# Restacking attention operands through DRAM, with extra products ahead of nine fills

## What was changed

Queries and keys (and, in the second attention, the normalised output) are written from their halves to a scratch tensor in DRAM, each half twice, so that a stack can be read back as one block of 48 rows: ten writes and eight reads an image. The columns of the weights are permuted on the way in to fit. The second attention's halves are now formed after a transposition in float32, not before one in float16. `fh` and `fl` are rings of three. `keep_dense` multiplies weights by weights into a buffer about to be filled; it is called before the transposes XT, PT and FT and before the first product of each value sum. All four job lists are new.

```diff
+XR, HALVES, IMAGES, PROBS, AHEAD = 3, 3, 6, 4, 3
 PE_ORDER = (
-    "siv5:5 ats3:3 atv4:3 DSp:6 rm4:2 V:2 rm1:2 XT:1 atv2:3 rm0:2 ats0:3 atv3:3 ats1:3 rm5:2 SS:4 rm3:2 "
-    "atv5:3 rm2:2 sis2:5 sis3:5 atv0:3 FT:6 MT:2 atv1:3 sis0:5 siv2:5 QK:1 siv3:5 DAp:3 FN:6 sis1:5 PT:3 "
-    "sis4:4 tok sis5:4 PR:3 ats2:2 siv0:5 siv1:5 siv4:4 ats4:2 ats5:2")
+    "ats1:3 atv4:3 ats2:3 atv5:3 rm3:2 rm0:2 V:2 DSp:6 sis4:5 SS:4 XT:1 atv0:3 ats3:3 atv1:3 rm1:2 atv2:3 "
+    "rm2:2 sis5:5 sis2:5 atv3:3 FT:6 rm5:2 rm4:2 siv4:5 DAp:3 QK:1 MT:2 sis3:5 FN:6 siv5:5 PT:3 sis0:4 tok "
+    "sis1:4 PR:3 siv2:5 ats4:2 siv3:5 ats5:2 siv0:4 ats0:2 siv1:4")
 SP_ORDER = (
-    "dsn:5 dmx:3 dqh:2 dql:2 stp:7 ldx:-2")
+    "rqk:2 ldx:-2 wsh:4 wsl:4 rsn:4 wqh:1 wql:1 dmx:2 stp:6")
...
+            def write(dst, tile, done):
+                rows, parts = dst.shape[0], dst.shape[2]
+                for part in range(parts):
+                    src = tile[rows * part:rows * part + rows, :, :].rearrange("p a n -> p (a n)")
+                    sp.dma_start(dst[:, :, part, :], src.unsqueeze(1).broadcast_to([rows, 2, src.shape[1]]))\
+                      .then_inc(done, 16)
+            def read(tile, x, src, done):
+                sp.dma_start(tile[SLOT * x:SLOT * x + 3 * HD, :, :].rearrange("p g n -> p (g n)"), src)\
+                  .then_inc(done, 16)
...
+                elif s == "wsh":
+                    sp.wait_ge(hi_T["S"], m + 1)
+                    write(sn_d[i][:, 1:3], sh[m % HALVES], sn_out[m % HALVES])
+                elif s == "wsl":
                     banks.wait_freed(sp, ("SS", m))
+                    write(sn_d[i][:, 0:4:3], sl[m % HALVES], sn_out[m % HALVES])
+                elif s == "rsn":
+                    sp.wait_ge(sn_out[m % HALVES], 96 * (m // HALVES + 1))
+                    rows = sn_d[i].rearrange("(x r) k g n -> x k r (g n)", x=2)
+                    for x in range(2):
+                        read(lT[i], x, rows[x, 1:4], sn_in[i])
+                        read(rT[i], x, rows[x, 0:3], sn_in[i])
...
+            def keep_dense(b):
+                pe.matmul(b[:, :], wt[:, 0, 0, 0:128], wt[:, 0, 0:4, 0:128], start=True, stop=True)
             def transposed(job, i):
                 b = bank[banks.slot(job)]
+                keep_dense(b)
...
                 if kt == 0:
                     pvr.wait_free(pe, sums)
+                    keep_dense(pv[b])
                 probr.wait_full(pe, job)
```

More of the change, by code:

```diff
@@ L40 @@
 KFF = FF // 128
-XR, IMAGES, PROBS, AHEAD = 3, 6, 4, 3
+XR, HALVES, IMAGES, PROBS, AHEAD = 3, 3, 6, 4, 3
 PE_ORDER = (
[3 rows of a table removed]
[3 rows of a table added]
 ACT_ORDER = (
-    "XH:1 SE:4 atp1:3 atp2:3 si2:5 si3:5 FH:6 atp0:3 si0:5 ME:2 QH:1 sip1:5 si1:5 PH:3 si4:4 si5:4 PSQ:3 "
-    "at2:2 sip0:5 at4:2 at5:2 sip2:4 at3:2 XN SH:3 VE:1 at0:2 at1:2")
+    "VE:2 atp2:3 si4:5 SH:4 XH:1 at3:3 atp0:3 si5:5 si2:5 atp1:3 FH:6 QH:1 ME:2 si3:5 PH:3 sip2:5 si0:4 si1:4 "
+    "PSQ:3 at4:2 sip1:5 at5:2 at0:2 at1:2 at2:2 sip0:4 XN")
 DVE_ORDER = (
-    "rx3:2 rx2:2 XL:1 sm2:5 sm3:5 FL:6 sm0:5 QL:1 DA:3 FO:6 sm1:5 PL:3 sm4:4 H BN sm5:4 VR:3 RS:3 SNM:3 DS:5 "
-    "rx4:1 rx1:1 rx0:1 SL:3 rx5:1")
+    "sm3:6 PL:4 sm0:5 H:1 sm1:5 BN:1 VR:4 RS:4 rx3:2 rx0:2 SNM:4 DS:6 sm4:5 SL:4 rx1:2 rx2:2 XL:1 sm5:5 sm2:5 "
+    "rx5:2 rx4:2 FL:6 DA:3 QL:1 FO:6")
 SP_ORDER = (
-    "dsn:5 dmx:3 dqh:2 dql:2 stp:7 ldx:-2")
+    "rqk:2 ldx:-2 wsh:4 wsl:4 rsn:4 wqh:1 wql:1 dmx:2 stp:6")
 class Ring:
@@ L132, in attention_phase @@
         wq = sb("wq", [DC + 1, 2, 2, 3 * D], F16)
-        wp32 = sb("wp32", [DC + 1, 2, D])
-        wp = sb("wp", [DC + 1, 2, 2, D], F16)
+        wp32 = sb("wp32", [DC + 1, 2, 2 * D])
+        wp = sb("wp", [DC + 1, 2, 2, 2 * D], F16)
         base = sb("base", [TR, 2, D])
@@ L148, in attention_phase @@
         tl = [sb(f"tl{i}", [DC + 1, 2, SEQ], F16) for i in range(IMAGES)]
-        fh = [sb(f"fh{i}", [128, 3, SP], F16) for i in range(IMAGES)]
-        fl = [sb(f"fl{i}", [128, 3, SP], F16) for i in range(IMAGES)]
+        fh = [sb(f"fh{k}", [128, 3, SP], F16) for k in range(HALVES)]
+        fl = [sb(f"fl{k}", [128, 3, SP], F16) for k in range(HALVES)]
+        sh = [sb(f"sh{k}", [DC, 2, SP], F16) for k in range(HALVES)]
+        sl = [sb(f"sl{k}", [DC, 2, SP], F16) for k in range(HALVES)]
+        qk_d = [nc.dram_tensor(f"qk_scratch{i}", (SLOT, 4, 2, 3 * SP), F16, kind="Internal").ap() for i in range(IMAGES)]
+        sn_d = [nc.dram_tensor(f"sn_scratch{i}", (2 * HD, 4, 3, 2 * SP), F16, kind="Internal").ap() for i in range(IMAGES)]
         lT = [sb(f"lT{i}", [128, NG, SP], F16) for i in range(IMAGES)]
@@ L155, in attention_phase @@
         mxT = [sb(f"mxT{i}", [HEADS, SP], F16) for i in range(IMAGES)]
-        st = [sb(f"st{i}", [TR, 2, HEADS, QUAD], F16) for i in range(IMAGES)]
         va = [sb(f"va{i}", [TR, 2, HEADS, QUAD]) for i in range(IMAGES)]
@@ L184, in attention_phase @@
         x_split = sem("x_split")
-        hi_T = {n: sem(f"hi_T_{n}") for n in ("X", "P", "F")}
+        hi_T = {n: sem(f"hi_T_{n}") for n in ("X", "P", "F", "S")}
         rstd_done = sem("rstd_done_a")
@@ L192, in attention_phase @@
         sn_done = sem("sn_done")
-        hi_sn = sem("hi_sn")
-        lo_sn = sem("lo_sn")
+        qk_out = [sem(f"qk_out{k}") for k in range(HALVES)]
+        sn_out = [sem(f"sn_out{k}") for k in range(HALVES)]
         exp_done = [sem(f"exp_done{k}") for k in range(PROBS)]
@@ L238, in xT_view @@
             return b[0:DC, 0:2 * SEQ].rearrange("p (c n) -> p c n", c=2)
-        def stack_view(b):
-            return b[:, :].bitcast(F16)[:, 0:3 * SP].rearrange("p (g n) -> p g n", g=3)
         def qk_view(k):
@@ L266, in _ @@
                     sp.dma_start(rT[i][row:row + 1, :, :], ones[:, :, :]).then_inc(ones_in, 16)
-            def restack(dst, row, i, src, block, rows, groups_at, done):
-                sp.dma_start(dst[i][row:row + rows, groups_at, 0:SEQ],
-                             src[i][block:block + rows, :, 0:SEQ]).then_inc(done[i], 16)
+            def write(dst, tile, done):
[7 more added lines that the diff above has]
+                  .then_inc(done, 16)
             def do(s, m, i, job):
@@ L276, in do @@
                     sp.dma_start(xt[m % XR][:, :, :], xT[m, :, :, :]).then_inc(x_in[m % XR], 16)
-                elif s == "dqh":
+                elif s == "wqh":
                     sp.wait_ge(hi_qk, m + 1)
[L279 to L285, removed]
-                    scores.wait_freed(sp, ("QK", m))
[L287 to L290, removed]
+                    write(qk_d[i][:, 1:3], fh[m % HALVES], qk_out[m % HALVES])
+                elif s == "wql":
+                    scores.wait_freed(sp, ("QK", m))
+                    write(qk_d[i][:, 0:4:3], fl[m % HALVES], qk_out[m % HALVES])
+                elif s == "rqk":
+                    sp.wait_ge(qk_out[m % HALVES], 64 * (m // HALVES + 1))
+                    rows = qk_d[i].rearrange("(w x r) k b n -> w x k r (b n)", w=2, x=2)
+                    for x in range(2):
+                        read(lT[i], x, rows[0, x, 1:4], restacked[i])
+                        read(rT[i], x, rows[1, x, 0:3], restacked[i])
                 elif s == "dmx":
@@ L296, in do @@
                                      mxT[i][NG * x:NG * x + NG, 0:SEQ]).then_inc(max_in[i], 16)
-                elif s == "dsn":
+                elif s == "wsh":
+                    sp.wait_ge(hi_T["S"], m + 1)
+                    write(sn_d[i][:, 1:3], sh[m % HALVES], sn_out[m % HALVES])
+                elif s == "wsl":
                     banks.wait_freed(sp, ("SS", m))
[L299 to L304, removed]
+                    write(sn_d[i][:, 0:4:3], sl[m % HALVES], sn_out[m % HALVES])
+                elif s == "rsn":
+                    sp.wait_ge(sn_out[m % HALVES], 96 * (m // HALVES + 1))
+                    rows = sn_d[i].rearrange("(x r) k g n -> x k r (g n)", x=2)
+                    for x in range(2):
+                        read(lT[i], x, rows[x, 1:4], sn_in[i])
+                        read(rT[i], x, rows[x, 0:3], sn_in[i])
                 elif s == "stp":
@@ L320, in _ @@
                 pool.memset(va[i][:, :, :, :], 0.0)
+            for half in (*fh, *fl, *sh, *sl):
+                pool.memset(half[:, :, SP - 1:SP], 0.0)
             pool.memset(zrow[:, :], 0.0).then_inc(consts_done, 1)
@@ L437, in do @@
                 elif s[:-1] == "rm":
-                    pe.wait_ge(restacked[i], 384 * (m // IMAGES + 1))
+                    pe.wait_ge(restacked[i], 64 * (m // IMAGES + 1))
                     four_heads(job, lT[i], rT[i], 3 * HD)
@@ L453, in do @@
                 elif s[:-1] == "sis":
-                    pe.wait_ge(sn_in[i], 256 * (m // IMAGES + 1))
+                    pe.wait_ge(sn_in[i], 64 * (m // IMAGES + 1))
                     four_heads(job, rT[i], lT[i], 3 * HD)
@@ L472, in do @@
                     banks.wait_free(pe, job)
-                    pe.wait_ge(lo_sn, m + 1)
```

(45 more changed lines are left out.)

## The program it belongs to

```python
q, k, v = heads(layernorm(h) @ qkv_w.T + qkv_b)          # 12 heads of 16
out  = softmax(q @ k.T * 16 ** -0.5) @ v
out  = out @ proj_w.T + proj_b
s    = out / max(norm_by_head(out), 1e-12)
sim  = s @ s.T * 10
out2 = softmax(where(sim < 0, -inf, sim)) @ v
h    = h + (out2 @ proj_w.T + proj_b)
h    = h + experts(layernorm(h))                          # untouched by the change
```

## Baseline

| | |
|---|---|
| time, median of 3 runs (lowest, highest) | 3722.48 us (3715.35, 3724.2) |
| the profiled execution's own time, its span | 3737.37 us, 3735.4 us |
| TensorE busy, share of the span | 2976.3 us, 80% |
| VectorE busy | 2080.1 us, 56% |
| ScalarE busy | 1625.2 us, 44% |
| mean granted TensorE clock | 0.737 |
| DMA bytes | 224.19 MB, mean 60 GB/s |

### One profiled run, no edit

One profiled execution on the slowest core, in us unless ns is written; L12 is line 12 of the kernel. 1 busy time (PEld: TensorE's weight loads), 2 busy tenths in 40 slices (PEclk: granted clock), 3 DMA queues, 4 the chain that ended last, 5 costly groups with the idle time before them and its releaser, 6 DMA issues. The chain is left out here.

```text
span 3735.4 us, 69847 instructions
## 1 busy us (share of the span) xinstructions
PE 2976.3 (80%) x25566; PEld 1936.1 (52%) x25566; DVE 2080.1 (56%) x4698; ACT 1625.2 (44%) x2834; POOL 830.2 (22%) x568
## 2 busy tenths in 40 slices
PE   2688788787887887887888878878477775999997
PEld 1455555454555554554555555545244443666665
DVE  2355555555555555555555555555477764555554
ACT  1244444444444444444444444444466552444443
POOL 2010000100100100100001001000044463666666
PEclk8666666666666666666666666665599897999999
DMA  1111211111111111111111111111344424555554
GB/s 56 40 39 41 48 41 41 46 42 41 47 42 42 46 42 48 41 41 47 42 41 46 43 43 44 42 29 26 106 147 155 138 96 117 81 80 84 80 80 49
DMA packets 296082, 224.19 MB, mean 60 GB/s; under 512 B 202982, under 2 KB 274349, under 8 KB 294430
## 3 DMA queue, kind: packets, MB, share of 16 engines
q1 hardware_dynamic: 253326, 176.71, 18.0%
q0 software_dynamic: 42432, 43.02, 7.6%
HBM read 98.43 MB, written 66.75 MB: 44 GB/s over the span
## 5 line engine op out<-in xcount | busy, mean ns | idle before, releaser
L539 ACT ACTIVATE probs<-score 99x788 f32<-99x788 f32 x768 | 627.9, 828 | 628.0 <-PE score L379 619.3
L639 DVE TENSOR_REDUCE mx<-score 99x4 f16<-99x788 f32 x384 | 374.9, 977 | 576.9 <-PE score L379 576.9
L328 POOL CAST xh<-xt 128x1182 f16<-128x1182 f32 x64 | 75.9, 1186 | 2163.6 <-DMA xt<-in_xT 2126.1
L394 PE MATMUL pv<-probs,va 99*32 99x197 f32 x6144 | 554.9, 458 | 1.4 <-DVE probs L673 1.3
L379 PE MATMUL score<-rT,lT 48*99 48x197 f16 x1536 | 218.1, 382 | 403.9 <-DMA rT<-fl 401.6
L673 DVE SCALAR_TENSOR_TENSOR probs<-score,probs 99x788 f32<-99x788 f32 x384 | 373.6, 974 | 152.3 <-ACT probs L539 150.2
L1372 POOL DMA_INDIRECT out<-ysb,xg x228 | 388.1, 1702 | 224.6 <-DMA out<-ysb,xg 126.3
L379 PE MATMUL score<-lT,rT 48*99 48x197 f16 (+1 forms) x3072 | 356.8, 318 | 74.9 <-DVE mx L639 45.3
L746 PE MATMUL GU_ro<-xsT_ro,wi 128*128 128x512 f16 x1710 | 389.5, 381 | 1.3 <-ACT xsT_ro L797 1.3
L379 PEld LDWEIGHTS score<-rT,lT 48*99 48x99 f16 x1536 | 104.6, 182 | 522.2 <-DMA rT<-fl 415.8
L379 PEld LDWEIGHTS score<-lT,rT 48*99 48x99 f16 (+1 forms) x3072 | 177.9, 151 | 280.1 <-issue 236.2
(11 more groups left out here) (172 smaller groups left out, 5426.5 us busy)
## 6 DMA issues: line engine op xcount, KB each, us to landing
xt<-in_xT SPq DMA_DIRECT2D x64, 591.0 KB, 3.9
xg<-dispatched SPq DMA_DIRECT2D x57, 402.0 KB, 3.1
wi<-in_w_in SPq DMA_DIRECT2D x9, 1920.0 KB, 8.3
lT<-fh SPq DMA_DIRECT2D x768, 18.5 KB, 1.9
rT<-fh SPq DMA_DIRECT2D x768, 18.5 KB, 1.9
acc<-h_scratch SPq DMA_DIRECT2D x25, 384.0 KB, 3.8
out<-acc SPq DMA_DIRECT2D x25, 384.0 KB, 2.9
lT<-fh SPq DMA_DIRECT2D x256, 36.9 KB, 2.0
```

The lines of the kernel that those rows point to most:

```text
L394: last = pe.matmul(pv[b][QUAD * q:QUAD * (q + 1), 0:SEQ], va[i][:, kt, 4 * gp + q, :], probs[k][:, j, gg * SEQ:(gg + 1) * SEQ], start=(kt ...
L539: ins = act.activation(probs[probr.slot(job)][:, :, :], score_view(scores.slot(score_job)), ACT.Exp, scale=ATT_SCALE if s[:2] == "at" else ...
L639: scores.freed(dve.tensor_reduce(dst, score_view(scores.slot(src)) .rearrange("p j (g n) -> p j g n", g=2), AX.X, ALU.max, negate=True), src)
```

## Timing with the edit

The edit saved 9.4% of the run time.

The changed kernel takes 3371.72 us (3364.72 to 3380.9) against 3722.95 us before; the ratio is 0.9062 with a 95% interval of 0.9035 to 0.9089. The saving of 351 us lies in the attention stage alone: in the two profiled executions the first transpose of the experts starts at 2311.6 us of the span where it started at 2679.3, 367.7 us earlier, and from there to the end it is 1054.3 us (3365.9 - 2311.6) against 1056.1 (3735.4 - 2679.3).

The account below looks back on a forecast made before the run. TensorE was taken to pace the attention stage at 40.0 us an image; 40.0 - 6.3 - 8.5 + 2.1 = 27.3, plus 2.3 of waits, about 29.6, saving 666 us, near 3,060; forecast 3,090 us, range 2,960 to 3,450.

Parts of the forecast that it names:

- the wait is the thing to remove: Attention stage: TensorE's one wait an image for restacked operands, 6.3 us, costs twice, since the clock falls after it.
- The sum's own way out: Attention stage: if the clock still falls for much of an image, products cost double, little of 8.5 us returns: 3,400-3,550 us.
- whose wait it was: Attention stage, TensorE: the first score matmul of the second attention waits for restacked operands, 6.3 us an image.
- the wait should go: 6.3 us: Attention stage: the second attention's reads come nearly a cycle before use, so its 6.3 us wait an image goes.
- the clock: TensorE in attention: without the stop the clock mostly holds, 21.5 us at half clock become 13.0, saving 8.5 us an image.
- the forecast's terms: Attention stage, an image: 40.0 - 6.3 (wait) - 8.5 (clock) + 2.1 (products) = 27.3 us, before 2.3 us of new waits.
- The nine added products: TensorE in attention: three before transposes, six before value sums, at 0.23 us each, add 2.1 us an image.
- the added waits for VectorE: Attention stage: VectorE's 22.6 us an image comes close to TensorE's time, so 2.3 us of new waits were added.

## Looking back

### Why the direction held and the saving came out at half

**The main cause of the gain** is the shorter wait of TensorE for the restacked queries and keys. Before, one queue issued 24 narrow copies an image at 0.64 us each, 16 us in a row, and TensorE stood 6.3 us an image (401.6 us in all) for the last of them; in the changed kernel it stands 2.8 us (180.4 us). Leaving out 8 of the 24 copies in the kernel before, and changing nothing else in its loop, cut that wait to 106.3 us and the time to 3344.3 us from 3729.75, which is as much as the whole change brought.

The saving has two parts: idle time of TensorE, and the time it is busy, which falls when the clock is higher. Both can be read from 500 to 2000 us of each trace, in us an image, with the images counted by their query and key products (to about half an image):

| kernel | images | us an image | TensorE busy | TensorE idle | mean clock |
|---|---|---|---|---|---|
| before | 38 | 39.5 | 32.1 | 7.4 | 0.66 |
| changed | 45 | 33.3 | 29.3 | 4.0 | 0.86 |
| changed, without the nine products | 46 | 32.6 | 28.3 | 4.3 | 0.80 |
| before, with the nine products | 38 | 39.5 | 34.6 | 4.9 | 0.67 |
| before, with 8 of 24 copies left out | 45 | 33.3 | 30.1 | 3.2 | 0.72 |
| changed, with reads as one block | 48 | 31.3 | 28.6 | 2.6 | 0.87 |

Of the 6.2 us that the change saves, 3.4 are idle time and 2.8 busy time, the nine products already paid. Fewer copies alone saved the same 6.2 us as 4.2 of idle and 2.0 of busy time.

**Right: the wait is the thing to remove, and the way is fewer and larger transfers.** The forecast rested on it, and the direction held. The time of 3371.72 us lies in the stated range of 2,960 to 3,450, but 282 us above the 3,090 that was forecast. The sum's own way out, a clock that still falls for much of an image and 3,400 to 3,550 us, came nearer, 28 us off.

**Wrong: whose wait it was.** The forecast gave it to the scores of the second attention and argued that their reads now come nearly a cycle early. The trace shows the row maxima of the first attention there: the names in a row put the moving operand first, the value projection follows the waiting products in both traces, and the copy that was waited for reads a tile that only the queries and keys use. That the direction held in spite of this is in part luck: the change merged the copies of both attentions. Nor do the second attention's reads come a cycle early: two of its score jobs stand in the same cycle of the job list as the reads (`rsn:4`, `sis0:4`, `sis1:4`), and TensorE waited for them 7 times in 1000 us, 6.5 us in all. The operands of the row maxima are still read shortly before use, so the step "the wait should go: 6.3 us" failed: 2.8 us stayed. They stayed because each of the four reads takes its 48 rows from DRAM as 3 groups of 16 and runs at a DMA share of 0.17 to 0.20. With the same bytes read as one block of 48 rows the wait for DMA was gone, and the kernel took 3190.99 us.

**Mis-sized: the clock.** The forecast turned 21.5 us of work at half clock into 13.0, an image at 29.6 us, near 3,060 us in all. Measured is 33.3 us an image, of which TensorE is busy 29.3 (878.74 / 30); the forecast's terms leave 32.3 - 8.5 + 2.1 = 25.9 us of work. So 3.4 of the missing 3.7 us are work, and the rest is waits: 4.0 us an image against 3.7 forecast (2.3 new ones, and 1.4 that were there). Without the added products the busy time fell from 32.1 to 28.3 us, 3.8 us where 8.5 were forecast. The mean clock of the stage rose from 0.67 to 0.86, not to 1.00, since short stops were still followed by stretches at half clock, though not every one: behind 1.7 us without work at 1017.6, TensorE was busy for all of 6 us, and the clock stood at 0.50, while a stop of 1.15 us that ended at 1007.46 was followed by 10 us at full clock. What decides between the two isn't shown. The Trainium skill, "TensorE: Matmul & The Clock Gate", Part 1, says that the throttled state is the default and that activity releases it. The rows agree that the clock falls behind stops and comes back in work, but busy time alone didn't bring it back soon: before the change TensorE was busy for 21.5 of 23 us at 0.50.

**The nine added products cost more than they return.** They were put at 2.1 us an image, from a product of the experts at 0.23 us, and thought to be a detail. In the attention stage the six before value sums hold TensorE for 0.31 us each at full clock and 0.48 at half, the three before transposes for 0.23 and 0.42, so nine take 2.6 to 4.1 us. The changed kernel without them took 3313.29 us, 58 us or 0.9 us an image less than with them, although its clock was lower (0.79 against 0.86). Put alone into the kernel before, they changed the clock from 0.67 to 0.68 and the time by a ratio of 1.0068. They filled part of the wait that was there, and the 24 us at half clock behind it remained.

**Not needed: the added waits for VectorE.** The forecast added 2.3 us for them. In the changed kernel all waits but the one for the row maxima's reads come to some 1.5 us an image (33.3 - 29.3 = 4.0 of idle time, less 74.4 us over 30 images, 2.5, for those reads), about the 1.4 us of before. More of them appear only in the run with block reads, where TensorE waits for VectorE.

**Open.** The job lists changed together with the route through DRAM, and no run separates the two. Something in the change beside the shorter wait and the products seems to raise the clock: the changed kernel without the products has more idle time than the kernel before with fewer copies (4.3 against 3.2 us an image), and yet a higher clock (0.80 against 0.72) and 1.8 us less busy time.

### What to carry to other kernels

When an engine waits for the last of many small copies, count the copies and multiply by the issue time of one before thinking of bandwidth: here 24 x 0.64 us = 15.4 us of issuing ended in a wait of 6.3 us, at a mean DMA share of 0.18. When copies are merged into larger ones, look at the DMA share while they run, since a large read whose outer dimension is small can leave much of the DMA unused, as here with 3 groups of rows (a share of 0.17 to 0.20). Work added to keep a clock up has to be timed by itself, against the same kernel without it; a higher granted clock isn't a gain by itself.

### What the runs showed of the hardware

- A TensorE that the profile shows as almost fully busy can stay at half clock: 23.2 of 24 us busy at 0.50 with nine 128x512 products an image in the stream, and 21.5 of 23 without.
- Stops of similar length had different ends: in the changed kernel 1.7 us without work was followed by some 7 us at 0.50, and 1.15 us by 10 us at 1.00; without the added products one of 1.2 us was followed by about 3.5 us and one of 4.3 us by 25 us or more; in the kernel before with fewer copies one of 1.4 us by some 20 us.
- Four reads of 111.4 KB ran at a share of 0.17 to 0.20 of the DMA engines when their rows came in 3 groups, and as blocks at 0.55, some stores in that window included. The image load issued behind them landed 8.2 us after its issue in the first case and 4.2 us in the second (medians of 64).
